# Softmax denominators of a transformer block summed on TensorE straight from the exponentials

## The edit

Every pair, quad and running addition is removed, with its waits, its buffers and its semaphores. TensorE multiplies each exponential tile itself with ones, directly ahead of the tile's product with the values: 16 units of key sums in each sweep. The ring of exponentials waits for the product with the values alone. The copy of the denominators (DEN_AT) moves from step 3 of the next sweep to step 1, and the loads of the MLP weights no longer wait for the last additions.

```diff
-DEN_AT, RECIP_AT, NORM_AT = 3, 6, 10
+DEN_AT, RECIP_AT, NORM_AT = LAG - 1, 6, 10
...
             sp.wait_ge(values_done, NKT * NG)
-            sp.wait_ge(pool_pairs, pair_added(LAST, PAIRS - 2, HG - 1)[1])
-            sp.wait_ge(dve_pairs, pair_added(LAST, PAIRS - 1, HG - 1)[1])
...
-            for s in range(NG):
-                for p in range(PAIRS):
-                    if not by_dve(s, p):
-                        for j in range(HG):
-                            add_pair(pool, s, p, j)
-                    if p % 2 == 1 and quad_engine(s, p // 2) == "pool":
-                        for j in range(HG):
-                            add_quad(pool, s, p // 2, j)
...
                 pe.wait_ge(exp_done, HG * (NKT * s + kt + 1))
+                key_sums(s, kt)
                 for j in range(HG):
                     f = slice(s * P + j * HD, s * P + (j + 1) * HD)
                     last = nc.tensor.matmul(o_ps[j * HD:(j + 1) * HD, :], vs[:, kt, f], prob[kt % RING][:, j, :],
                                             start=(kt == 0), stop=(kt == NKT - 1))
...
-            def key_sums(s, p, ends):
+            def key_sums(s, kt):
-                if p == 0 and s >= 1:
+                if kt == 0 and s >= 1:
                     pe.wait_ge(den_copied, s)
-                if s == LAST and p == 0:
-                    pe.wait_ge(running_sums, running_added(RUNNING - 1, HG - 1))
-                else:
-                    pe.wait_ge(*(quad_added(s, p // 2, HG - 1) if quad_engine(s, p // 2) else pair_added(s, p, HG - 1)))
                 for j in range(HG):
-                    last = nc.tensor.matmul(den_ps[j * HD:(j + 1) * HD, :], ones[:, :], pair[pair_slot(s, p)][:, j, :],
-                                            start=(p == 0), stop=((p, ends) == sum_units(s)[-1]))
-                if ends:
+                    last = nc.tensor.matmul(den_ps[j * HD:(j + 1) * HD, :], ones[:, :], prob[kt % RING][:, j, :],
+                                            start=(kt == 0), stop=(kt == NKT - 1))
+                if kt == NKT - 1:
                     last.then_inc(sums_done, 1)
...
                 if n >= RING:
                     act.wait_ge(values_done, n - RING + 1)
-                    act.wait_ge(*pair_added((n - RING) // NKT, (n - RING) % NKT // 2, j))
...
-                    for what, which, j in dve_adds(s).get(kt, ()):
-                        {"pair": add_pair, "quad": add_quad, "running": add_running}[what](dve, s, which, j)
```

More of the change, by code:

```diff
@@ L115 @@
 HEADS = range(HG)
[L116 to L126, removed]
 def maxima_in_step(s, kt):
@@ L258, in build @@
                      [("wv_lo", W, F32R), ("wv_sp", W, F32), ("hT_sp", W, F32), ("hT_sp2", W, F32), ("ada0", W, F32), ("ada1", W, F32)],
-                     [(f"prob{n}", [P, HG, CH], F32) for n in range(RING)] + [(f"pair{n}", [P, HG, CH], F32) for n in range(4)]
+                     [(f"prob{n}", [P, HG, CH], F32) for n in range(RING)] + [("pair_room", [P, 4, HG, CH], F32)]
                      + [("aT", [P, NG, CH], F32), ("rec", [P, CH], F32)],
@@ L271, in build @@
         st, part = [r[f"st{n}"] for n in range(NST)], r["part"]
-        prob, pair = [r[f"prob{n}"] for n in range(RING)], [r[f"pair{n}"] for n in range(4)]
+        prob = [r[f"prob{n}"] for n in range(RING)]
         aT, a_hi, a_lo, rec = r["aT"], r["a_hi"], r["a_lo"], r["rec"]
@@ L321, in build @@
         s_full, exp_done, values_done, sums_done = sem("s_full"), sem("exp_done"), sem("values_done"), sem("sums_done")
-        pool_pairs, dve_pairs, pool_quads, dve_quads, running_sums = sem("pool_pairs"), sem("dve_pairs"), sem("pool_quads"), sem("dve_quads"), sem("running_sums")
         o_copied, den_copied, rec_done, norm_done = sem("o_copied"), sem("den_copied"), sem("rec_done"), sem("norm_done")
@@ L359, in turn_bank @@
             return tr_first[n] if n < TT else tr_ps[n % 2]
[L361 to L403, removed]
         x_v = ins["x"].rearrange("(t p) d -> p t d", p=P)
@@ L797, in _ @@
                                 values(s - 1, NKT - LAG + kt)
[L798 to L804, removed]
             def turn_den():
@@ L837, in _ @@
             values(LAST, NKT - 1)
-            for p, ends in sum_units(LAST):
-                if sums_at(LAST, p) >= NKT:
-                    key_sums(LAST, p, ends)
             def fc1(f, half=None):
@@ L993, in upper1 @@
                 if n == 1:
-                    act.wait_ge(sums_done, all_summed(LAST))
+                    act.wait_ge(sums_done, NG)
                 nc.scalar.activation(w1_hi[n][:, :, :], w1_raw[n][:, :, :], ACT.Copy).then_inc(w1_hi_done, 1)
             def copy_denominators(s):
-                act.wait_ge(sums_done, all_summed(s))
+                act.wait_ge(sums_done, s + 1)
                 if s >= 1:
```

## The computation

```python
q, k, v = split_heads(modulate(_layernorm(x, ln1_w, ln1_b), msa_shift, msa_scale) @ qkv_w + qkv_b)   # 16 heads of 32
scores = jnp.einsum('bhqd,bhkd->bhqk', q, k) / jnp.sqrt(jnp.float32(HD))
attn = jax.nn.softmax(scores, axis=-1)
a = jnp.einsum('bhqk,bhkd->bhqd', attn, v)
...
x = x + msa_gate[:, None, :] * (a @ proj_w + proj_b)
...   # layernorm, modulate, fc1, gelu, fc2, gated residual
```

## Baseline

| what | us |
|---|---|
| median of 3 runs (540.5 to 542.46) | 542.46 |
| the profiled execution | 542.18 |
| its span on the slowest core, shown below | 540.4 |
| spans of the 8 cores | 528.1 to 540.4 |

### Profiler output for the unedited kernel

How to read it: one execution, slowest core, us unless ns; L and a number is a source line. 1 busy time by engine, 2 the same in 40 slices (tenths; PEclk the granted TensorE clock), 3 DMA queues, 4 the chain that set the end, 5 groups by cost and what they waited for, 6 DMA issues and landing times.

```text
span 540.4 us, 6447 instructions; the slowest of 8 cores (528.1 to 540.4 us)
## 1 busy us (share of the span) xinstructions
PE 472.7 (87%) x2304; PEld 297.3 (55%) x2304; DVE 382.9 (71%) x568; ACT 231.4 (43%) x424; POOL 239.0 (44%) x172
## 2 busy tenths in 40 slices
PE   0588999999977899999999999997764965999997
PEld 0377787787755544444444444332221665788886
DVE  7557567878648688767977698389998899553313
ACT  1554414334101665656555665675550551423110
POOL 6310000000000488958886787989792188000000
PEclk9779899999989799999999999997785986999999
DMA  7938997751187022250532000160020940000002
GB/s 222 292 114 198 254 296 161 277 143 72 46 217 187 2 59 61 59 118 1 106 90 60 2 20 3 44 211 4 18 78 11 314 162 0 1 1 1 0 1 78
DMA packets 29016, 53.78 MB, mean 100 GB/s; under 512 B 2920, under 2 KB 2984, under 8 KB 28984
## 3 DMA queue, kind: packets, MB, share of 16 engines
q1 hardware_dynamic: 28984, 53.37, 35.1%
HBM read 41.72 MB, written 11.56 MB: 99 GB/s over the span
## 4 chain that ended last, share of the span: by engine, by line
PE 61%; DVE 24%; DMA 6%; issue 5%; POOL 3%; ACT 1%; SPq 0%; DVEq 0%; ACTq 0%
PE bank L676 12%; PE bank L634 10%; PE bank L742 9%; PE bank L868 8%; PE bank L751 7%; PE bank L854 6%; DVE mpart L1107 5%; PE bank L764 4%; DVE pair L403 3%; POOL pair L385 2%; DVE pair L393 2%; DMA k_dram<-st 2%; DVE h_lo L1289 2%; DMA qs<-mrow 1%; DMA ks<-k_dram 1%
## 5 line engine op out<-in xcount | busy, mean ns | idle before, releaser
L385 POOL TENSOR_TENSOR pair<-prob 128x512 f32<-128x512 f32 x120 | 170.2, 1450 | 88.8 <-ACT prob L985 66.4
L1107 DVE TENSOR_REDUCE mpart<-bank 128x1 f32<-128x512 f32 x256 | 163.6, 684 | 62.1 <-PE bank L634 61.1
L985 ACT ACTIVATE prob<-bank 128x512 f32<-128x512 f32 x256 | 136.5, 602 | 88.3 <-PE bank L742 78.2
L742 PE MATMUL bank<-qs,ks 97*128 97x512 f32 x256 | 106.2, 447 | 8.5 <-ACT prob L985 4.2
L634 PE MATMUL bank<-ks,qs 96*128 96x512 f32 x256 | 105.2, 419 | 8.0 <-DVE mpart L1107 4.0
L742 PEld LDWEIGHTS bank<-qs,ks 97*128 97x128 f32 x256 | 49.0, 197 | 85.1 <-ACT prob L985 68.2
L751 PE MATMUL bank<-prob,vs 128*32 128x512 f32 x512 | 71.0, 627 | 2.6 <-ACT prob L985 2.6
L564 POOL TENSOR_TENSOR rstd<-var_eps,minus_half 128x1 f32<-128x1 f32 x20 | 12.3, 613 | 121.3 <-DVE var_eps L1066 121.3
L634 PEld LDWEIGHTS bank<-ks,qs 96*128 96x128 f32 x256 | 49.3, 193 | 29.0 <-DVE mpart L1107 15.3
L1049 ACT ACTIVATE g<-bank,cols 128x512 f32<-128x512 f32 x16 | 11.0, 689 | 60.1 <-PE bank L854 57.9
L1353 DVE CAST g_hi<-g 128x512 fp32r<-128x512 f32 x16 | 6.8, 425 | 41.5 <-PE bank L868 41.5
(11 more groups left out here) (134 smaller groups left out, 768.4 us busy)
## 6 DMA issues: line engine op xcount, KB each, us to landing
ks<-k_dram SPq DMA_DIRECT2D x48, 256.0 KB, 7.3
k_dram<-st SPq DMA_DIRECT2D x16, 512.0 KB, 7.0
w_raw<-in_fc_w SPq DMA_DIRECT2D x8, 1024.0 KB, 10.8
ada<-in_ada_w SPq DMA_DIRECT2D x6, 1024.0 KB, 10.3
x_in<-in_x SPq DMA_DIRECT2D x8, 512.0 KB, 8.5
qs<-q_dram SPq DMA_DIRECT2D x12, 256.0 KB, 8.0
q_dram<-st SPq DMA_DIRECT2D x4, 512.0 KB, 8.5
wk_raw<-in_qkv_w SPq DMA_DIRECT2D x2, 512.0 KB, 13.6
```

What stands on the lines that cost most here:

```text
L385: engine.tensor_tensor(pair[pair_slot(s, p)][:, j, :], prob[2 * p % RING][:, j, :], prob[(2 * p + 1) % RING][:, j, :], ALU.add).then_inc(d ...
L742: nc.tensor.matmul(score_bank(n)[:, :], ks[s % 2][:, j, kt * P:(kt + 1) * P], qs[s % 3][:, j, :], start=True, stop=True).then_inc(s_full, 1)
L985: nc.scalar.activation(prob[kt % RING][:, j, :], score_bank(HG * n + j)[:, :], ACT.Exp, scale=SCALE).then_inc(exp_done, 1)
L1107: nc.vector.tensor_reduce(mpart[:, jq, c:c + 1], mx_ps[n % NBANK][:, :], AX_X, ALU.max).then_inc(mx_free, 1)
```

## Measured

The kernel now needs 1.5% more time.

The changed kernel takes 549.61 us (median of 4 runs, 548.92 to 551.0) against 541.8 (540.5 to 542.46): 1.015 times as long, 95% interval 1.012 to 1.018, so 8 us slower. The profiled execution took 549.54 us, its span on the slowest core (core 3) is 547.8. In some executions the cores of one die show a lower granted clock than the others and take longer; such executions, and such cores of a profile, are left out of every time and median here.

What follows compares the result with a forecast made beforehand. TensorE was taken to bound the first three sweeps and, after the change, the last too. First three 18 to 22 us longer, last sweep 52, ending at 414 to 418 against 417.3, plus 1 behind: 541 us, range 534 to 551.

Steps and rivals of the forecast that it cites:

- What a unit of key sums costs beside the product with the values: In the attention sweeps on TensorE: a unit set beside the values adds only 0.86 us, against 1.19 standing alone.
- The first three sweeps: First three attention sweeps: 48 steps of 3.94 us less 4 give 185, so the last sweep starts 18 to 22 later.
- The last sweep's pace: Last attention sweep: TensorE sets it too, with 16 steps of 2.98 us (2.12 + 0.86).
- The loss and the gain nearly cancel: Whole attention: the last sweep starts 18 to 22 us later but ends at 414 to 418, where it ended at 417.3.
- Behind it I add 1 us: Behind the attention: 1 us more, for copies one behind the other (0.6 us each) and MLP weights starting no earlier.
- the gain: Last sweep without GpSimd and VectorE additions: 52 us together, ending at 414 to 418, where it ended at 417.3.
- The way to slower that was named: Added units at 1.19 us each, exponentials or maxima late: 21 us more, about 560; half gives 551; slower 0.28.

## Looking back

### Why the prediction was wrong

541 us was forecast, with a range to 551, so no loss; 549.6 came, 8 us more than the 541.8 of the kernel before.

The main cause of the measured outcome: in the first three sweeps TensorE was already the limit, and 16 units of key sums a sweep in place of 6 made them 20.8 us longer (173.1 to 193.9, median core); in the last sweep, where the additions on VectorE and GpSimd were the limit, taking them away saved only 12.4 us (59.3 to 46.9). The balance, 8.4 us, is the loss. A third quantity is paid in both kernels and cancels: for about 5 us VectorE stands still beside GpSimd's multiplication of the first quarter of the second MLP weight by its gate. Before, that wait lay inside the last sweep, which took 63.9 us with it and 59.3 without; now it lies behind the attention. With the multiplication left out, the kernel before took 537.2 us; the changed kernel took 543.8 with it left out and 543.9 with it moved to where VectorE does not wait for it: 6.6 us apart. With the new sums in the last sweep alone and the old ones ahead of it, the kernel took 531 to 532 us, 9 less than before.

Point by point:

- What a unit of key sums costs beside the product with the values (forecast 0.86 us, and 3.94 us a step) was right: a step of the first three sweeps measures 3.93.
- The first three sweeps (forecast 18 to 22 us longer) were right: 20.8 on the median core, 17.3 from slowest core to slowest core.
- The last sweep's pace (forecast 2.98 us a step, set by TensorE) was right: 2.98, at full clock, where the profile before grants 0.5 to 0.8 of it in the last four of the sweep's five slices.
- The balance, "The loss and the gain nearly cancel", failed: the forecast had the attention end between 3 us sooner and 1 us later, and on the median core it became 4.1 us longer (236.8 to 240.8, from the first score to the copy of the last denominators). The forecast of the attention after, 237 to 241 us, was near: the cores measure 240.1 to 241.7, its upper end. But it was set against the one core before whose rows it used, the slowest, whose first three sweeps had taken 175.9 us and whose attention 240.3; on the median core they had taken 173.1 and 236.8. From slowest core to slowest core the two do cancel (240.3 and 240.1); the 3 us that this one core had more than the others before were booked as if every execution had them.
- "Behind it I add 1 us" is the step that failed most plainly: it measures 5.4 on the median core (5.7 to 11.1, from the copy of the last denominators to the first residual tile). The prediction saw that the MLP weights' buffers come free later against the attention's end, and priced the load, but not what the load releases. GpSimd's multiplication follows the load by itself, and its 4.5 us now fall beside the small operations of VectorE on which the projection waits. On five cores it starts 0.3 to 0.9 us ahead of VectorE's copy of the reciprocals, and the copy takes 3.9 to 4.5 us instead of 0.43. On the other three the copy slips past, and the first operation behind it with two inputs in SBUF (L1138) takes 3.0 to 4.5 us instead of 0.35. On the slowest core TensorE sits idle for 4.1 us until the copy is done and then goes on at a mean granted clock of 0.60 of full for 3.9 us, most of it at the lower of its two levels (1.2 of 2.4 GHz), and nine projection matmuls take 3.66 us instead of the 2.19 before.
- The same oversight hid in the gain: 4.6 of the 17 us by which the last sweep shrank were not the additions but this wait. The kernel before without the multiplication has a last sweep of 59.3 us instead of 63.9 and is 1.0% faster.
- The way to slower that was named, units at 1.19 us with late exponentials or maxima, did not occur: after, TensorE is busy 19.8 to 20.0 us of every 20 in the three sweeps. Before, it was busy 18.9 to 19.9 us of every 20 (94 to 99 percent, on the profiled core), a little less than the "97 to 99 percent" that the prediction read; the profile's digits themselves say only 90 percent or more.

The Trainium skill, "SBUF — State Buffer", section "SBUF: two separate sides", says that VectorE and GpSimd share one pair of ports by an exclusive lock: a VectorE operation with two SBUF inputs (beside a GpSimd operation that reads SBUF), or one in a two-port mode, waits for the whole of a GpSimd operation that started first. The traces agree for operations with two inputs: on core 0 after, the three products of an SBUF and a PSUM operand (L1133) run at their usual pace beside GpSimd, and the two operations with two SBUF inputs behind them (L1138), 0.64 us otherwise, take 3.30, the first of them until 0.15 us behind GpSimd's end. That the copy waits is measured; in which mode it runs no trace shows. VectorE on core 0 after, where GpSimd multiplies from 420.56 to 425.12:

```profile
420.30 0.43 DVE L1164 COPY rec<-rec_flat 128x512 f32<-128x512 f32 x1
421.47 0.68 DVE L1133 TENSOR_TENSOR aT<-aT,bank 128x128 f32<-128x128 f32 x3 [0.75 <-PE bank L693]
422.23 3.30 DVE L1138 SCALAR_TENSOR_TENSOR a_lo<-aT,cols,a_hi 128x128 fp32r<-128x128 f32 x2
```

Not tried: the additions as before in the first three sweeps, the new sums in the last, and the multiplication moved into the middle of that sweep. What these would give together is open.

### What to carry to other kernels

Split a change that takes work from two engines and gives it to a third by stage: here it gained where the additions were the limit and lost where TensorE was, and the half that gains, the new sums in the last sweep alone, is worth 9 us (531 to 532 us measured). When an engine comes free or a stage ends sooner, list what now starts at another moment, loads first and then the work that each load releases, and look at what runs beside it there. Before a stall is booked as the change's cost, look for the same instruction in the trace before: it may have stalled something else. Here 5 us of stall were in both kernels. And read the trace of more than one core before a sum is set against it: here the first three sweeps of the one core whose rows were used were 3 us longer than those of the median core.

### What the hardware showed that was not expected

A 4.5 us GpSimd operation on 128x2048 float32 holds up VectorE's copy, or its first operation with two SBUF inputs, until about its own end, however short they are: a copy of 0.43 us took 3.9 to 4.5 where GpSimd had started first. Operations with an input in PSUM ran beside it at their usual pace (0.27 us for the reciprocals, 0.68 for three products).

The same shows in the additions that the change removes. In the kernel before without the multiplication, VectorE's running additions in the last sweep pass 1.67 us apart while GpSimd adds pairs and 0.60 apart once it has stopped. So the two engines that shared the additions seem to have held each other up, and part of the last sweep's gain may be that; no run separates it from the number of the additions.

The prices that the forecast took from the kernel before came out again after: four float32 products of 32 columns each, side by side, cost 0.99 us at the head of a block and 0.86 us behind another block of the same kind, and the next wide matmul costs 0.43 instead of 0.24. The price of a unit depends on its neighbour.
